# Shift, signs and convolution of two images in one pipeline, with the average from border sums

**Profile.** The page is one execution under the profiler, slowest core; times in us unless marked ns, Lnnn a source line. Parts: engine busy times, 40 slices in busy tenths (PEclk is TensorE's granted clock), DMA queues, the critical chain, the costliest instruction groups (busy, mean ns, idle before and its releaser), DMA issues.

```text
span 432.0 us, 10129 instructions; the slowest of 8 cores (422.7 to 432.0 us)
## 1 busy us (share of the span) xinstructions
PE 339.9 (79%) x3688; PEld 204.5 (47%) x3688; DVE 266.1 (62%) x539; ACT 179.9 (42%) x360; POOL 81.8 (19%) x110
## 2 busy tenths in 40 slices
PE   0011004779899699999899999998999998999995
PEld 0011001435455445666556666665676664565442
DVE  2765787547996766647555535666434667557554
ACT  1009947248565437344356534355555422000000
POOL 9104810065610201321001103000202200200000
PEclk9999999697999999999999999999999999999998
DMA  7999997087602722986501727500635922773455
GB/s 194 317 317 325 311 285 230 11 243 248 196 2 51 234 60 81 305 261 243 196 1 51 240 64 212 220 1 2 202 94 148 342 87 85 248 317 155 169 222 208
DMA packets 21633, 77.51 MB, mean 179 GB/s; under 512 B 2896, under 2 KB 3536, under 8 KB 21584
## 3 DMA queue, kind: packets, MB, share of 16 engines
q0 software_dynamic: 11456, 46.41, 33.3%
q1 hardware_dynamic: 10128, 30.45, 21.1%
HBM read 60.73 MB, written 12.85 MB: 170 GB/s over the span
## 4 chain that ended last, share of the span: by engine, by line
PE 59%; DVE 14%; DMA 9%; issue 9%; POOL 2%; ACT 2%; SPq 2%; DVEq 1%; ACTq 0%; POOLq 0%
PE main L490 14%; PE turned L542 10%; PE side L611 6%; DMA image<-in_x 5%; PE vps L554 5%; PE main L456 5%; PE main L505 4%; PE side L595 3%; PE turned L490 3%; PE side L588 3%; DMA ring<-in_x,start 3%; PE main L471 2%; DVE image L1028 2%; DVE stat L1090 2%; SPq L315 2%
## 5 line engine op out<-in xcount | busy, mean ns | idle before, releaser
L733 ACT ACTIVATE tout<-turned 112x512 f32<-112x512 f32 x112 | 61.0, 594 | 121.6 <-PE turned L542 116.5
L490 PE MATMUL main<-image,wnorm 128*128 128x448 f32 x184 | 77.3, 558 | 0.1
L391 POOL DMA_DIRECT2D ring<-in_R x52 | 28.0, 540 | 210.7 <-PE side L611 168.2
L542 PE MATMUL turned<-slate,image 128*112 128x128 f32 x448 | 62.0, 283 | 4.4 <-DVE image L1028 4.4
L693 ACT ACTIVATE junk<-image,nk 128x896 bf16<-128x896 f32 x56 | 58.0, 1039 | 2.6 <-DVE image L1031 2.5
L542 PEld LDWEIGHTS turned<-slate,image 128*112 128x112 f32 x448 | 48.9, 136 | 19.3 <-issue 18.9
L490 PEld LDWEIGHTS main<-image,wnorm 128*128 128x128 f32 x184 | 33.5, 192 | 33.1 <-issue 33.0
L1028 DVE SCALAR_TENSOR_TENSOR image<-main,cbias,image 128x896 f32<-128x896 f32 x28 | 32.1, 1145 | 20.4 <-PE main L477 15.0
L1031 DVE SCALAR_TENSOR_TENSOR image<-main,image 128x896 f32<-128x896 f32 x28 | 30.0, 1087 | 20.0 <-PE main L505 17.1
L554 PE MATMUL vps<-tout,slate 112*32 112x128 f32 x896 | 36.5, 282 | 0.5 <-ACT tout L733 0.5
L611 PE MATMUL side<-ring,stat 128*32 128x128 f32 x736 | 28.6, 276 | 4.3 <-DVEq L1103 4.0
(11 more groups left out here) (185 smaller groups left out, 515.4 us busy)
## 6 DMA issues: line engine op xcount, KB each, us to landing
ring<-in_R POOLq DMA_DIRECT2D x52, 512.0 KB, 5.6
image<-in_x SPq DMA_DIRECT2D x28, 448.0 KB, 13.6
out<-image SPq DMA_DIRECT2D x26, 448.0 KB, 2.8
conv_in<-in_R POOLq DMA_DIRECT2D x12, 512.0 KB, 7.1
conv_in<-conv_in SPq DMA_DIRECT2D x20, 114.0 KB
shared<-shared SPq DMA_DIRECT2D x8, 114.0 KB
out<-image SPq DMA_DIRECT2D x4, 224.0 KB, 3.0
slate<-in_late SPq DMA_DIRECT2D x1, 660.0 KB, 6.8
```

Source lines behind the costliest of these rows:

```text
L391: nc.gpsimd.dma_start(rbuf[slot], ins["R"][k // 2, :, s]).then_inc(r_in[slot], 16)
L490: nc.tensor.matmul(banks[:, h, 0:PAIR], wnorm[b][:], image[b][:, first:first + PAIR], start=True, stop=False, skip_group_check=True)
L542: last = nc.tensor.transpose(turned[0:HALF, h, P * l:P * (l + 1)], image[b][:, first:first + HALF], con["k_ident"])
L733: nc.scalar.activation(tout[u % TOUT][:, h, :], turned[0:HALF, h, :], ACT.Copy).then_inc(a_copied, 1)
```

**Starting point.**

| | before |
|---|---|
| time, median of 3 runs | 432.82 us (430.19 to 440.15) |
| the profiled execution's own time | 433.57 us |
| its span, slowest core | 432.0 us |
| span of all eight cores | 422.7 to 432.0 us |
| granted TensorE clock, mean by core | 0.974 to 0.990 |
| TensorE matmul busy | 339.9 us, 79% |
| VectorE busy | 266.1 us, 62% |
| ScalarE busy | 179.9 us, 42% |
| GpSimd busy | 81.8 us, 19% |
| HBM read and written | 60.73 MB and 12.85 MB |

**Reference program.**

```python
def _L0_conv_ref(x, W, b, y):          # a shift by a data-dependent offset, 0 to 28
    offsets = jnp.clip(jnp.mean(x, axis=(1, 2)) @ W + b, 0, 28).astype(jnp.int32)
    ...                                 # row i, column j takes row i-dy, column j-dx, zero outside

def _L1_conv_ref(x, W, b):             # binary 3x3 convolution
    y = conv(sign(x), sign(W).sum(axis=0), padding='SAME')
    return y + b.sum(axis=0)

def _L2_conv_ref(x, R_real, R_imag, W, b):   # 32 x 32 lowest modes mixed over channels
    D = dct_matrix(nY)
    v = rfft(einsum('kn,bcxn->bcxk', D, moveaxis(x, -1, -3)), axis=-2)[..., :32, :32]
    u = einsum('kn,bcxk->bcxn', D, irfft(einsum('ijab,ejab->eiab', R, v)))
    return relu(moveaxis(u, -3, -1) + x @ W.T + b)

x = x + _L0_conv_ref(_gn(x), ...)
x = x + _L1_conv_ref(_gn(x), ...)
x = x + _L2_conv_ref(_gn(x), ...)
x = x + _L3_conv_ref(_gn(x), ...)      # the same function as layer 2
```

**Change tried.**

- The sum of image 0 or 1 after the shift is worked out ahead of the additions: the known mean of the whole image, less the last rows and columns that the shift pushes out (`last_rows`, `last_cols`, `outside`), corrected by the corners.
- The additions no longer accumulate. GpSimd only multiplies a strip by the column mask; the mean of the strip goes in once, as a bias on the whole strip of the image (`bias_strip`). The first two tiles of an image keep their own masking on VectorE.
- Phase 0 starts after the first tiles: each unit of phases 0 and 1 adds the tile that a coming signs pass needs (`TILES_AT`, `SIGNS_AT`), and each signs pass waits for its tiles.
- Image 1: eight tiles are loaded ahead, their sums are made on TensorE (`sum_x1`) and their squares on ScalarE; six tiles are loaded from ScalarE's queue later. Its statistics are finished at unit 6 and its offsets at unit 9 of phase 0.
- 11 places hold gathered tiles in place of 9, the convolution's weights are prepared between the steps of image 0's statistics, and the steps of spectrum 0 come one unit later.

```diff
-SHIFT_UNITS = tuple(range(2, 8)) + (0, 1) + tuple(range(8, UNITS))
-ROW_TILES = (6, 7)
-POOL_MASKS = (3, 5, 9, 11, 13)
-MASK_LAG = 3
+SHIFT_TILES = NB * UNITS
+ROW_UNITS = 2
 R_ALIAS = 4
-SHIFT_RING = RING + 3
-MATRICES_AFTER = 8
-X1_AHEAD = 10
-LOWER_AT = 2
+MOVED = 11
+LAST_MOVED = 2
+X_ORDER = (12, 13) + tuple(range(12))
+X1_AHEAD = 8
+X1_SQUARES_AHEAD = 8
+LOWER_AFTER = 5
+MATRICES_AFTER = 7
+CHAIN_AT = 6
+X1_TAKES = 1 + UNITS + UNITS - X1_AHEAD
+REGIONS = ((UL * 12, LINES), (0, UL * 6), (UL * 6, UL * 12))
+TILES_AT = {u: (u + 5,) for u in tuple(range(9)) + tuple(range(UNITS, 23))}
+TILES_AT.update({10: (14,), 11: (15,), 12: (16,), 13: (17, 18)})
+SIGNS_AT = {1: 2, 3: 3, 5: 4, 7: 5, 9: 6, 12: 7, 14: 8, 16: 9, 18: 10, 20: 11, 22: 12, 24: 13}
+LAST_ROWS = MAXOFF // QG
...
-            for n in range(UNITS):
+            for n in X_ORDER:
...
-                if n == 3:
-                    sp.dma_start(wraw, ins["L1_conv_W"].rearrange("p (m t c) -> p m t c", m=4, c=C)).then_inc(w_in, 16)
-                if n >= X1_AHEAD:
-                    sp.wait_ge(gathered[n % SHIFT_RING], 16 * (n // SHIFT_RING + 1))
+            sp.dma_start(wraw, ins["L1_conv_W"].rearrange("p (m t c) -> p m t c", m=4, c=C)).then_inc(w_in, 16)
+            for n in X_ORDER[0:X1_AHEAD]:
...
+            def mask_strip(at):
+
+                pool.wait_ge(gathered[moved_slot(at)], 16 * moved_gathers(at))
+                strip = moved[moved_slot(at)].rearrange("p (l q) -> p l q", q=SIZE)[:, :, 0:MAXOFF]
+                nc.gpsimd.tensor_tensor(strip, strip, cm[at // UNITS][:].unsqueeze(1).to_broadcast([P, UL, MAXOFF]),
                                         ALU.mult).then_inc(strip_masked, 1)
...
-            for j in range(UNITS):
-                gather(0, j)
+            for at in range(UNITS):
+                gather(at)
+                if at - 2 >= ROW_UNITS:
+                    mask_strip(at - 2)
+            mask_strip(UNITS - 2)
+            mask_strip(UNITS - 1)
             pool.wait_ge(start_ready, 2)
-            for j in range(UNITS + MASK_LAG):
-                if j < UNITS:
-                    gather(1, j)
-                if j - MASK_LAG in POOL_MASKS:
-                    mask_strip(j - MASK_LAG)
+            for at in range(UNITS, SHIFT_TILES):
+                gather(at)
+                if UNITS + ROW_UNITS <= at - 2 < 2 * MOVED - 3:
+                    mask_strip(at - 2)
+                if at == 2 * MOVED - 1:
+                    mask_strip(at - 2)
+                    mask_strip(at - 1)
+                    for s in range(RING):
+                        load_r(0, s)
+                if at > 2 * MOVED - 1:
+                    mask_strip(at - 1)
+            mask_strip(SHIFT_TILES - 1)
...
+            def sum_x1(i):
+
+                pe.wait_ge(x_in[1][X_ORDER[i]], 16)
+                for h in range(2):
+                    first = UN * X_ORDER[i] + PAIR * h
+                    last = nc.tensor.matmul(vps[:, 0:PAIR], con["k_ident"], image[1][:, first:first + PAIR],
+                                            start=(i == 0 and h == 0), stop=(i == X1_AHEAD - 1 and h == 1),
+                                            skip_group_check=True)
+                if i == X1_AHEAD - 1:
+                    last.then_inc(x1_sums_full, 1)
+
+            shift_average(0, 0)
+            shift_average(0, 1)
+            sum_x1(0)
+            shift_average(0, 2)
+            for i in range(1, 5):
+                sum_x1(i)
+            conv_bias()
+            sum_x1(5)
+            shift_average(0, 3)
+            sum_x1(6)
+            sum_x1(7)
...
+            guess_x1()
+            for i in range(X1_SQUARES_AHEAD):
+                square_x1(i)
+                if i == 0:
                     root(0)
-                    act.wait_ge(nx_ready, 1)
-                take(cols, ACT.Square, {"bias": nx[:]}, xsq[:, n:n + 1])
-                if n == 1:
+                if i == LOWER_AFTER:
                     lower_strip(0)
                     lower_rows(0, 0)
                     lower_rows(0, 1)
-                if n == MATRICES_AFTER:
+                if i == MATRICES_AFTER:
                     conv_matrices()
-            root(1)
+                    load_x1(8)
+                    load_x1(9)
+                    copy_x1_sums()
             for u in range(2 * UNITS):
+                if u == 0:
+                    act.wait_ge(edge_full[0], 32)
+                    load_x1(10)
+                    load_x1(11)
+                if u == 1:
+                    load_x1(12)
+                    load_x1(13)
                 if u >= 1:
                     copy_turned(u - 1)
                 if u >= 2 and ends_rowspec(u - 2):
                     copy_columns(u - 2)
-                if u >= 1:
+                if u + X1_SQUARES_AHEAD < UNITS:
+                    square_x1(u + X1_SQUARES_AHEAD)
+                if u == CHAIN_AT + 2:
+                    root(1)
+                for n in SQUARES.get(u, ()):
+                    square(n)
+                if u == CHAIN_AT + 3:
+                    lower_strip(1)
+                    lower_rows(1, 0)
+                if u == CHAIN_AT + 4:
+                    lower_rows(1, 1)
+                if u >= UNITS:
                     square(u - 1)
-                if u == LOWER_AT:
-                    lower_strip(1)
-                if LOWER_AT < u <= LOWER_AT + 2:
-                    lower_rows(1, u - LOWER_AT - 1)
-                if u == UNITS + 2:
+                if u == UNITS + 4:
                     root(NB)
-                if u == UNITS + 4:
+                if u == UNITS + 5:
                     second_stationaries(0)
...
+            def last_rows(b):
+
+                for n in (12, 13):
+                    dve.wait_ge(x_in[b][n], 16)
+                nc.vector.tensor_reduce(lastrow[b], image[b][:, SIZE * TAIL:].rearrange("p (l q) -> p l q", q=SIZE), AX.X, ALU.add)
+
+            def last_cols(into, b, part):
+
+                lo, hi = REGIONS[part]
+                for n in range(lo // UL, hi // UL):
+                    dve.wait_ge(x_in[b][n], 16)
+                cols = image[b][:, SIZE * lo:SIZE * hi].rearrange("p (l q) -> p q l", q=SIZE)[:, SIZE - MAXOFF:, :]
+                nc.vector.tensor_reduce(into, cols, AX.X, ALU.add)
+
             def means_0():
-                for n in range(UNITS):
+                for n in X_ORDER:
                     dve.wait_ge(x_in[0][n], 16)
                     for h in range(2):
                         first = UN * n + PAIR * h
                         last = nc.vector.bn_stats(xstat[:, 2 * n + h, :], image[0][:, first:first + PAIR])
+                    if n == 13:
+                        last_rows(0)
+                        last_cols(lastcol[0][:, 0, :], 0, 0)
+                    if n == 5:
+                        last_cols(lastcol[0][:, 1, :], 0, 1)
                 link(last)
                 link(nc.vector.bn_aggr(mv[:], xstat[:, :, :].rearrange("p n s -> p (n s)")))
                 dve.sem_inc(mean_in, 1)
-
-            def guess_1():
-
-                dve.wait_ge(x_in[1][0], 16)
-                link(nc.vector.tensor_reduce(sm[:, 30:31], image[1][:, 0:SIZE], AX.X, ALU.add))
-                nc.vector.tensor_scalar(nx[:], sm[:, 30:31], -1.0 / SIZE, None, ALU.mult).then_inc(nx_ready, 1)
+                last_cols(lastcol[0][:, 2, :], 0, 2)
...
+            def bias_strip(b):
+
+                first = UL * ROW_UNITS
+                strip = image[b][:, SIZE * first:].rearrange("p (l q) -> p l q", q=SIZE)[:, :, 0:MAXOFF]
+                nc.vector.tensor_tensor(strip, strip, colbias[b][:].unsqueeze(1).to_broadcast([P, LINES - first, MAXOFF]),
+                                        ALU.add).then_inc(strip_biased, 1)
+
+            def outside(b):
+
+                wish_y, wish_x = sm[:, 12:13], sm[:, 13:14]
+                last = con["k_lastc"].unsqueeze(1)
+                corner = corners[b]
+                tail = image[b][:, SIZE * TAIL:].rearrange("p (l q) -> p l q", q=SIZE)[:, :, SIZE - MAXOFF:]
+                parts = 3 if b == 0 else 2
+                nc.vector.tensor_scalar(sm[:, 34:35], sm[:, 20:21], float(LINES - 8), sm[:, 0:1], ALU.add, ALU.mult)
+                nc.vector.scalar_tensor_tensor(out=sm[:, 38:39], in0=nbias[b][:], scalar=2.0, in1=sm[:, 0:1],
+                                               op0=ALU.mult, op1=ALU.add)
+                nc.vector.tensor_scalar(sm[:, 39:40], lin[b][:, 0:1], -1.0 / NPIX, None, ALU.mult)
+                nc.vector.scalar_tensor_tensor(out=lastcol[b], in0=last.to_broadcast([P, parts, MAXOFF]), scalar=wish_x,
+                                               in1=lastcol[b], op0=ALU.is_le, op1=ALU.mult, accum_out=sm[:, 32:33])
+                link(nc.vector.scalar_tensor_tensor(out=corner, in0=last.to_broadcast([P, LAST_ROWS, MAXOFF]), scalar=wish_x,
+                                                    in1=tail, op0=ALU.is_le, op1=ALU.mult))
+                if b == 1:
```

(124 more changed lines are left out.)

176 lines of the change are left out of this document (85 added, 91 removed).

**Outcome.** Slower: a run takes 1.4% more time than it did.

The change makes the kernel slower: 437.88 us, the median of 20 runs, against 431.72 us for the kernel before over 20 runs beside it; the ratio is 1.0142, with a 95% interval of 1.0106 to 1.0178. Some executions of any kernel are slower as a whole, at a lower granted clock; ratios leave them out, and the one profile that comes from such an execution, that of the kernel with the later edge wait (433.1 us, where the median is 429.0 us), gives upper bounds of its lengths.

The account below looks back on a forecast made before the run. TensorE was taken as nearly full from 70.9 to 203.7 us, with VectorE setting the pace from 108 to 136 us. Terms 18 - 3 - 2 - 1 + 3 = 15 us off 432.8 us gave 417 us, range 405 to 428.

Parts of the forecast that it names:

- The first signs at about 52 us, a head start of 18 us: Convolution start: 43.8 us plus some 8 us for three tiles, strip and signs pass; 18 us gained, not all kept.
- VectorE has slack, so its extra work is mostly absorbed, 3 us: VectorE, 64 to 205 us: about 18 us added against some 8 us removed, 42 us of slack; 3 us charged.
- Image 1's statistics and offsets inside the convolution, a stall of 2 us: Image 1's statistics, offsets and first gather, 7.5 us for image 0, now inside the convolution; 2 us charged for a stall.
- Spectrum 0 one unit later costs 1 us: Spectrum 0's steps, one unit later: costs nothing unless its matrices come late; 1 us charged.
- An even start of the stage gives back perhaps 3 us: Start of the convolution stage: an even start returns perhaps 3 us.
- the sum 18 - 3 - 2 - 1 + 3: Whole kernel: head start less VectorE work, image 1 stall and spectrum 0, plus even start; 15 us saved after rounding.
- one way to lose all 18 us, at 434 us: VectorE's fixed order: waiting for image 1's late tile delays every addition, two banks stop TensorE; slower overall had 7%.

Follow-up runs that it names:

- the kernel with the later edge wait: The changed kernel, with edge matmuls reading the signs themselves and waiting for the edge copies one unit later: 429.0 us, ratio 0.9979 to the kernel before.

**Why the prediction was wrong.**

The main cause: in the changed kernel the additions of the shifted tiles stand inside the convolution, in front of the signs passes, and each signs pass of phase 1 (the convolution of image 1) is made two units ahead of its use, where all but the first two were made five ahead. TensorE then waits for the copies of the signs to other partitions, 11.0 us by the median over the cores, where it never waited before, and its waits for VectorE's answers to spectrum 0 (the modes of image 0, mixed during phase 1) grow from 4.6 to 11.2 us. Together with the clock that falls behind such waits and with work that VectorE has more, the two convolution phases are 24 us longer (152.3 against 128.3 us), and the start was only 17 to 18 us earlier. Two sets of runs show it from both sides. The kernel before with nothing changed but signs made that late is 5.85% slower (95% interval 3.8 to 7.9%) and gets 16.8 us of waits for copies. The changed kernel with a unit more for the copies, its edge matmuls fed with other data, is level with the kernel before (ratio 0.9979), and with spectrum 0's steps moved ahead of the signs as well it is 1.9% faster (0.9814; 1.4% against the 431.7 us that the kernel before took beside the other runs). These two edits take 8.7 of the 24 us back, and the first bias addition comes 2.8 us earlier (57.7 against 60.5 us); that turns the sign of the result and does not reach the forecast of 417 us.

Step by step:

- The first signs at about 52 us, a head start of 18 us: right within 1.3 us. The first signs pass starts at 52.5 us and the convolution at 54.2 us, 16.7 us earlier; over the eight cores the first bias addition comes at 60.5 us by the median, where it came at 78.4 us.
- VectorE has slack, so its extra work is mostly absorbed, 3 us: mis-sized. In the two phases VectorE works 16.8 us more by the medians (5.6 and 11.2 us). With 16.9 us taken out again, the additions of the tiles made over 112 of their 896 columns only, the kernel gained 6 us. VectorE works in a fixed order, and at 68% busy in this stage it did not absorb the work for nothing.
- Image 1's statistics and offsets inside the convolution, a stall of 2 us: the stall was larger. Units 9 to 11 took 14.7 us (102.3 to 117.0 us), where they took 7.0 us (121.2 to 128.2 us). The 7.5 us that the forecast set beside it are only the stretch from image 0's offsets to its first tile (36.25 to 43.81 us), without the statistics. The border sums of image 1 are not what cost the time: without them the ratio was 1.0154 and the two units took 14.2 us. What the rest of that chain costs was not run.
- Spectrum 0 one unit later costs 1 us: wrong. The steps were costed by whether their matrices come in time. They come; VectorE's answers do not, since in the new order they stand behind a tile addition and a signs pass. Waits of 3.1, 3.0 and 2.5 us in the slowest core are theirs.
- An even start of the stage gives back perhaps 3 us: nothing of it can be seen, as a stall for a copy (4.3 us, at unit 4) lies in it and the first phase is 9.0 us longer by the median (66.1 against 57.1 us).
- Missing altogether: the copies of the signs. This is the step that failed; the sum 18 - 3 - 2 - 1 + 3 puts them at nothing, and the runs show 11.0 us of waits for them, of which a unit more of lead gives 8 us back. The diff changes no line of them, and the profile of before shows no wait for them. The lead was part of what the change spent. One of the waits, 2.3 us at the first unit, is not from a shorter lead: the copies are issued 6.1 us ahead of that matmul, where they were 5.8 us ahead in the kernel before.
- The sum itself: 432.8 less 15 is 417.8 us, which was put down as 417.

The prediction named one way to lose all 18 us, at 434 us: VectorE's fixed order becomes the limit, as a late tile of image 1 holds all of it. The order did cost time, but the late tile did not happen: VectorE's waits between 54 and 212 us hold none for a gather or a mask. They are for TensorE, 35.9 us on its convolution:

```profile
DVE image L1173 <- PE main L520: 35.9, 12, 5.4
DVE wide L1219 <- PE side L633: 3.3, 2, 2.1
```

At the longest wait the copies are late because of other traffic. In that stretch, 134 to 144 us, the DMA engines are 0.77 busy, and the copies have landed 6.3 us behind their first issue. When the sets of spectrum 0 were loaded one by one in place of six in a burst, and image 1's last tiles one a unit, they had landed after 2.9 us, the wait at that place fell from 5.0 to 0.5 us, and others appeared elsewhere; the time did not fall (ratio 1.0150). The Trainium skill, page "DMA: Bandwidth & Descriptors", section "Issuing engines are not separate DMA queues", says that transfers issued from different engines run on the same DMA engines and interleave. The trace agrees: the copies are issued by SyncE and the sets by GpSimd, and the copies landed 3.4 us sooner once the sets were spread.

What stays open: the kernel with both edits (a unit more for the copies, spectrum 0's steps ahead of the signs) still needs 15 us more for the two phases than the kernel before, with 22.9 us of TensorE idle in place of 10.0. Some 4.3 us are still for copies, 4.3 us for the sets, and the rest follows additions and answers of VectorE; how this would split by amount and order of its work was not run.

**What to carry to other kernels.**

Before a stage is started earlier, list what each of its hand-overs had as lead, also those that no wait shows: copies that no wait showed at five units of lead were waited for at two. Take their time from a stretch with the other traffic in it: two copies of 114 KB each took 2.9 us here beside few transfers and 6 to 8 us beside many. When steps share one engine that works in order, moving one forward moves another back; try the two together, since each alone can look useless or harmful (here a unit more for the copies gave the ratio 0.9979, spectrum 0's steps first 1.0318, and both 0.9814). Slack of an engine averaged over a stage did not tell whether its next answer came in time.

**What the runs showed of the hardware.**

- A wait cost more than its length. In the changed kernel the granted clock is 0.91 from 134 to 144 us and 0.64 in the 7 us behind it, between the two levels of 2.4 and 1.2 GHz, and eight transposes take 1.95 us in place of 1.06. Over the two phases TensorE's matmul busy time rose by 6.7 us by the medians (125.0 against 118.3 us) for the same matmuls. The Trainium skill, page "TensorE: Matmul & The Clock Gate", section "What's actually happening", says that a hardware block sets the clock by how busy the array has been recently; the trace agrees, as the clock falls behind the idle 5.0 us.
- Two DMA copies of 114 KB within SBUF took 5.8 us from the second issue to the matmul that waited for them at 143.8 us, and 7 us in the kernel before with late signs. With the bulk loads spread it was 2.4 us (131.5 to 133.9 us), at a DMA share of 0.26 from 130 to 134 us.
